# A fused block of attention, state-space groups and routing: new orders in attention, moved set-up at the stage seams, realigned buffers

**Profile.** The page is one execution under the profiler, slowest core; times in us unless marked ns, Lnnn a source line. Parts: engine busy times, 40 slices in busy tenths (PEclk is TensorE's granted clock), DMA queues, the critical chain, the costliest instruction groups (busy, mean ns, idle before and its releaser), DMA issues. The chain is left out here.

```text
span 3559.2 us, 79867 instructions
## 1 busy us (share of the span) xinstructions
PE 3271.4 (92%) x27964; PEld 1765.9 (50%) x27964; DVE 2847.9 (80%) x4095; ACT 1926.8 (54%) x2907; POOL 840.4 (24%) x604
## 2 busy tenths in 40 slices
PE   6766776699999999999999999999999999999975
PEld 4544554355555555555555555555555555555533
DVE  6878888688787888888877788888888777888878
ACT  5767776555545555555555555555555545555533
POOL 4545553111111112111111111122111111112113
PEclk9888998899999999999999999999999999999987
DMA  2112111432232223223422322233233332422202
GB/s 57 48 56 68 45 43 60 134 103 90 79 114 88 78 84 113 78 84 104 110 89 83 108 90 78 78 108 90 85 89 118 96 83 78 119 78 78 77 22 83
DMA packets 141135, 299.42 MB, mean 84 GB/s; under 512 B 15008, under 2 KB 60704, under 8 KB 131872
## 3 DMA queue, kind: packets, MB, share of 16 engines
q1 hardware_dynamic: 138912, 290.44, 27.7%
q0 software_dynamic: 2176, 8.39, 0.7%
HBM read 247.93 MB, written 50.86 MB: 84 GB/s over the span
## 5 line engine op out<-in xcount | busy, mean ns | idle before, releaser
L789 PE MATMUL bank<-work 128*128 128x512 f16 x7680 | 1729.4, 380 | 0.0
L789 PEld LDWEIGHTS bank<-work 128*128 128x128 f16 x7680 | 737.2, 99 | 875.1 <-issue 2.4
L1046 DVE SCALAR_TENSOR_TENSOR work<-bank,cw,work 128x488 f32<-128x488 f32 (+2 forms) x1152 | 840.7, 730 | 207.6 <-ACT work L929 137.0
L829 PE MATMUL bank<-work 128*128 128x512 f16 x3120 | 708.0, 380 | 2.4 <-DVE acc L1029 2.4
L934 ACT ACTIVATE work<-work 128x512 f32<-128x512 f32 x384 | 241.7, 629 | 706.8 <-DVE work L1046 706.4
L929 ACT ACTIVATE work<-bank,cb,cw 128x512 f32<-128x512 f32 x384 | 297.4, 775 | 598.6 <-PE bank L789 598.6
L272 POOL TENSOR_TENSOR work<-work 128x896 f16<-128x896 f32 x72 | 153.7, 2135 | 1796.6 <-ACT work L267 1796.6
L829 PEld LDWEIGHTS bank<-work 128*128 128x128 f16 x3120 | 305.9, 98 | 329.3 <-issue 6.4
L1059 DVE TENSOR_TENSOR_SCAN work<-work,eye 128x512 f32<-128x512 f32 x256 | 402.4, 1593 | 0.0
L1029 DVE SCALAR_TENSOR_TENSOR acc<-bank,work,acc 128x512 f32 x260 | 194.0, 746 | 215.1 <-PE bank L829 215.0
L1052 DVE TENSOR_TENSOR work<-bank,dt_tok 128x512 f32<-128x512 f32 x256 | 175.3, 685 | 89.0 <-PE bank L853 89.0
(11 more groups left out here) (146 smaller groups left out, 3571.1 us busy)
## 6 DMA issues: line engine op xcount, KB each, us to landing
work<-in_w_all SPq DMA_DIRECT2D x154, 448.0 KB, 4.4
work<-xt SPq DMA_DIRECT2D x64, 1024.0 KB, 4.8
work<-da SPq DMA_DIRECT2D x128, 512.0 KB, 7.0
w_split<-work SPq DMA_DIRECT2D x72, 320.0 KB, 7.1
work<-w_split SPq DMA_DIRECT2D x24, 512.0 KB, 4.3
wo_split<-work SPq DMA_DIRECT2D x72, 128.0 KB, 7.5
acc<-in_x SPq DMA_DIRECT2D x32, 256.0 KB, 3.3
work<-w_split SPq DMA_DIRECT2D x8, 1024.0 KB, 5.8
```

What stands on the lines that cost most here:

```text
L789: mm = pe.matmul(b[:, :], w_g[:, w_part, n, k, :], xT[:, par, x_part, k, :], start=s == 0, stop=s == len(steps) - 1)
L829: mm = pe.matmul(bank[6 + q % 2][:, :], yn[:, y_part, t, q * P:(q + 1) * P], w_o[:, w_part, t, :], start=s == 0, stop=s == len(steps) - 1)
L1046: dve.scalar_tensor_tensor(out=o[:, :, s:], in0=h[:, :, 0:SEQ - s], scalar=cw[:, bass.ds(i, 1), tap], in1=o[:, :, s:], op0=ALU.mult, op1=A ...
```

**Old kernel.**

| what | value |
|---|---|
| time before, median of 3 (lowest to highest) | 3559.23 us (3556.74 to 3559.4) |
| the profiled execution | 3560.95 us, span 3559.2 us |
| PE / DVE / ACT / POOL busy | 3271.4 / 2847.9 / 1926.8 / 840.4 us (92 / 80 / 54 / 24%) |
| projections (L789), 128x512 float16 | 7680 matmuls, 1729.4 us |
| output products (L829), 128x512 float16 | 3120 matmuls, 708.0 us |
| mean granted TensorE clock | 0.963 |

**Reference program.**

```python
x = x + xattn(layernorm(x), ctx, ctx, mask)   # 32 heads of 16, 8 key heads, 128 context rows
x = x + mamba(layernorm(x), in_proj_w, conv_weight, conv_bias, dt_bias, A_log, D, norm_weight, out_proj_w)
x = x + ffn(layernorm(x), router_weight, router_bias, expert_bias)

# xattn: probs = softmax(q k^T / sqrt(16) + mask); out = probs v
# mamba: gate, hbc, dt = split(h @ in_proj_w.T); xBC = silu(conv4(hbc))
#   dt_p = softplus(dt + dt_bias); dA = exp(-exp(A_log) dt_p)
#   state = state * dA + (dt_p x) B^T;  y = state C + D x   (scan over 64 tokens)
#   out = (rmsnorm_per_group(y) * norm_weight * silu(gate)) @ out_proj_w.T
# ffn: scores = softmax(h @ router_w.T + router_b); top 8 of 64
#   out = h * sum(top) + top_scores @ expert_bias
```

**Patch.** Attention: the work of two neighbouring halves is interleaved in another order on each engine (pe_values is taken apart into pe_turn_probs and pe_weigh), and the reduction goes in two operations of 8 heads each; GpSimd now subtracts the first 8 heads and VectorE the last 8. Seams: x is loaded ahead of the constants, the barriers b_go and c_go are replaced by waits for single results, the buffers of the group stage are cleared at the start, and the first tile of the second stage is normalized within the last attention turn. In the last stage the normalization goes from VectorE to ScalarE, with a shift made on GpSimd. The buffers of the group stage are laid out anew; the weights w_g start at word 18240 of the work tensor, before at 18225.

```diff
-        def dve_softmax(dve, i, half):
+        def dve_low(dve, i, half):
+
             dve.wait_ge(a_masked.sem, a_masked.at(i, 4 * half + 4))
-            dve.tensor_reduce(low[:, half, :], prob[:, half, :, :].rearrange("p g (h t) -> p (g h) t", t=T_CTX),
-                              AX_X, ALU.min).then_inc(a_max.sem, 1)
-            dve.wait_ge(a_max.sem, a_max.at(i, half + 1))
+            for part in range(2):
+                dve.tensor_reduce(low[:, half, 8 * part:8 * part + 8], heads_of(half, part), AX_X, ALU.min).then_inc(a_max.sem, 1)
+
+        def dve_subtract(dve, i, half):
+            dve.wait_ge(a_max.sem, a_max.at(i, 2 * half + 2))
+            heads = heads_of(half, 1)
+            dve.tensor_tensor(heads, heads, low[:, half, 8:16].unsqueeze(2).broadcast_to([P, 8, T_CTX]), ALU.subtract) \
+                .then_inc(a_sub.sem, 1)
+
+        def pool_subtract(pool, i, half):
+            pool.wait_ge(a_max.sem, a_max.at(i, 2 * half + 1))
             heads = heads_of(half, 0)
-            dve.tensor_tensor(heads, heads, low[:, half, 0:8].unsqueeze(2).broadcast_to([P, 8, T_CTX]), ALU.subtract) \
-                .then_inc(a_sub.sem, 1)
-
-        def pool_subtract(pool, i, half):
-            pool.wait_ge(a_max.sem, a_max.at(i, half + 1))
-            heads = heads_of(half, 1)
-            pool.tensor_tensor(heads, heads, low[:, half, 8:16].unsqueeze(2).broadcast_to([P, 8, T_CTX]), ALU.subtract) \
+            pool.tensor_tensor(heads, heads, low[:, half, 0:8].unsqueeze(2).broadcast_to([P, 8, T_CTX]), ALU.subtract) \
                 .then_inc(a_psub.sem, 1)
-        def act_exp(act, i, half):
-            for part, ready in enumerate((a_sub, a_psub)):
-                act.wait_ge(ready.sem, ready.at(i, half + 1))
-                heads = heads_of(half, part)
-                act.activation(heads, heads, ACT.Exp, scale=-1.0).then_inc(a_exp.sem, 1)
-
-
-
-        def pe_values(pe, i, half, par, first=False, middle=None):
-            def turn_probs(m):
+        def act_exp(act, i, half, part):
+            if part == 0:
+                act.wait_ge(a_psub.sem, a_psub.at(i, half + 1))
+            else:
+                act.wait_ge(a_sub.sem, a_sub.at(i, half + 1))
...
@@ -495,16 +489,16 @@
                 .then_inc(a_res.sem, 1)
-        SQUARES, SPLITS = 1, 5
-
-        def a_turns(engine, turn, between=None):
+        SQUARES, SPLITS = 1, 6
+
+        def a_turns(engine, turn):
             turn(0, 0, 0, first=True)
             turn(1, 0, 1)
-            with engine.Fori(SQUARES, SPLITS) as r:
+            with engine.Fori(SQUARES, SQUARES + 4) as r:
                 for par in range(2):
                     turn(2 * r + par, r, par, square=(r - SQUARES) * 2 + par, tile=r - SQUARES)
-            if between is not None:
-                between()
...
         used[0] = 0
-        cv = view(3, TOK)
+        w_o = halves(view(2, 4, DM // 2))
         bc = view(2, TOK)
         xs = view(4, TOK)
         yn = halves(view(2, 4, TOK // 2))
+        gs0 = view(4, TOK)
+        cv = view(3, TOK)
         sq = view(TOK)
-        w_o = halves(view(2, 4, DM // 2))
+        assert used[0] >= b_end
+        y = view(4, TOK)
+        gs = (gs0, view(4, TOK))
+        ones = view(P)
         y_max = view(8)
         wo_u = view(1)
         rs = view(4)
-        y = view(4, TOK)
         ms = view(4)
         rr = view(4)
-        ones = view(P)
-        gs = view(2, 4, TOK)
-
-        used[0] = max(used[0], b_end)
+        used[0] = C_STAGE
+
         q_buf = view(UNIT)
         p_buf = view(UNIT)
         p_half = halves(view(2, UNIT // 2))
         sums = view(2 * TILES)
         bound = view(8)
         o_fac = view(4)
-        c_free = used[0]
+        assert used[0] <= C_FREE
+        used[0] = C_FREE
         w_g = halves(view(2, CT + GATES, KT * P // 2)).rearrange("p s n (k c) -> p s n k c", k=KT)
         xT = halves(view(2, 2, KT, TOK // 2))
         da = view(4, HG * SEQ)
@@ -730,6 +727,7 @@
         dtx = view(4, 4 * P)
         c_end = used[0]
         ones_ab = da[:, 3, 0:P]
+        b_xh = da
...
-        def d_dve_norm(dve, n, par, late=True):
-            dve.wait_ge(d_rp.sem, d_rp.at(n, 1))
-            if late:
-                dve.wait_ge(d_sc.sem, d_sc.at(n - 2, 4))
+        def d_act_norm(act, n, par, first=False):
+            act.wait_ge(d_rp.sem, d_rp.at(n, 3))
+            if not first:
+                act.wait_ge(d_sc.sem, d_sc.at(n - 2, 4))
+            act.sem_inc(stand, 1)
             for q in range(4):
-                dve.tensor_scalar(d_xh[:, par, q, :], acc[:, d_slot(n) * 4 + q, :], d_mv[:, q, 0:1], d_rstd[:, q:q + 1],
-                                  ALU.subtract, ALU.mult).then_inc(d_xn.sem, 1)
+                act.activation(d_xh[:, par, q, :], acc[:, d_slot(n) * 4 + q, :], ACT.Identity, scale=d_rstd[:, q:q + 1],
+                               bias=d_shift[:, 1, q:q + 1]).then_inc(d_xn.sem, 1)
...
+            pool.wait_ge(d_rp.sem, d_rp.at(n, 1))
+            pool.sem_inc(stand, 1)
+            pool.tensor_tensor(d_shift[:, 0], d_mv[:, :, 0], d_rstd, ALU.mult).then_inc(d_rp.sem, 1)
+            pool.wait_ge(d_rp.sem, d_rp.at(n, 2))
+            pool.sem_inc(stand, 1)
+            pool.tensor_tensor(d_shift[:, 1], d_zero, d_shift[:, 0], ALU.subtract).then_inc(d_rp.sem, 1)
...
-            for dst, src in ((ident[:, :], ident_in), (parity[:, :], parity_in), (eye[:, :], eye_in),
-                             (cw[:, :, :], conv_w), (cb[:, :], conv_b), (dsk[:, :], d_skip), (nw[:, :], norm_w),
+            load_x(sp, 0, first=True)
+            load_ctx(sp, 0, 0, first=True)
+            for dst, src in ((ident[:, :], ident_in), (parity[:, :], parity_in),
                              (maskb[0:SEQ, :], mask), (maskb[SEQ:P, :], mask)):
                 sp.dma_start(dst, src).then_inc(consts_in, 16)
-            load_x(sp, 0, first=True)
-            load_ctx(sp, 0, 0, first=True)
             load_x(sp, 1)
             load_ctx(sp, 1, 1, first=True)
+            for dst, src in ((eye[:, :], eye_in), (cw[:, :, :], conv_w), (cb[:, :], conv_b), (dsk[:, :], d_skip),
+                             (nw[:, :], norm_w)):
+                sp.dma_start(dst, src).then_inc(more_in, 16)
...
-            def turn(i, r, par, first=False, late=False, last=False, square=None, split=None, tile=None):
-                if not first:
-                    pool_residual(pool, i - 1, 1)
+            def turn(i, r, par, first=False, late=False, last=False, square=None, split=None, tile=None, total=False):
                 if not late:
                     pool_rstd(pool, i + 2)
                 pool_subtract(pool, i, 1)
+                if not first:
+                    pool_residual(pool, i - 1, 1)
+                if not last:
+                    pool_subtract(pool, i + 1, 0)
+                else:
+                    b_pool_rstd(pool, 0)
+                pool_residual(pool, i, 0)
                 if not late:
                     pool_values(pool, i + 2, par, r + 1)
-                pool_residual(pool, i, 0)
-                if not last:
-                    pool_subtract(pool, i + 1, 0)
                 if split is not None:
                     pool_low(pool, split)
...
-            pool.wait_ge(b_tk.sem, b_tk.at(TILES - 1, 1))
-            pool.wait_ge(b_sp.sem, b_sp.at(TILES - 1, 4))
-            pool.wait_ge(b_da.sem, b_da.at(TILES - 1, 16))
-            for par in range(2):
-                pool.wait_ge(b_st[par].sem, b_st[par].at(TILES // 2 - 1, 16))
-            pool.memset(y, 0.0).then_inc(c_xd.sem, 4)
-            pool.memset(w_o.bitcast(F32), 0.0).then_inc(c_init.sem, 1)
-            pool.memset(wo_u, 1.0).then_inc(c_init.sem, 1)
-            pool.memset(ones, 1.0).then_inc(c_init.sem, 2)
-            pool.wait_ge(c_init.sem, 4)
-            pool.sem_inc(c_go, 5)
             with pool.Fori(0, G) as g:
...
+
+            def turn(i, r, par, first=False, late=False, last=False, square=None, split=None, tile=None, total=False):
+                if not first:
+                    act_copy_probs(act, i - 1, 1, 0)
+                    act_copy_probs(act, i - 1, 1, 1)
+                act_exp(act, i, 0, 0)
                 if not last:
                     act_front_x(act, i + 1)
-                act_copy_probs(act, i, 0, first, middle=None if last else lambda: act_front_k(act, i + 1))
-                act_outT(act, i, 0)
-                act_exp(act, i, 1)
-                if not late:
-                    act_norm(act, i + 2)
-                act_copy_probs(act, i, 1)
-                act_outT(act, i, 1)
+                if not first:
+                    act_outT(act, i - 1, 1)
+                act_exp(act, i, 0, 1)
+                act_copy_probs(act, i, 0, 0, first)
                 if not last:
-                    act_exp(act, i + 1, 0)
+                    act_front_k(act, i + 1)
+                act_copy_probs(act, i, 0, 1, first)
                 if square is not None:
```

(193 more changed lines are left out.)

50 lines of the change are left out of this document (23 added, 27 removed).

**Predicted.** Each stage is bound by whichever engine runs without a gap, TensorE in the group stage. Gains of 42 (attention) + 8 + 13 (seams) + 5 (start) + 20 (last stage) = 88 us take 3559 to 3471 us, between 3430 and 3512.

**Outcome.** Faster: a run takes 2.2% less time than it did.

The changed kernel takes 3481.45 us, median of four runs (3479.89 to 3483.36), against 3559.32 us. The ratio is 0.9783, with a 95% interval of 0.9766 to 0.98: faster by 2.2%, and within the range that was given. Its profiled execution took 3483.36 us, with a span of 3481.3 us.

The account below looks back on a forecast made before the run.

Parts of the forecast that it names:

- Attention, forecast 42 us: Attention stage: new order makes scores half a pair ahead; half of about 100 us idle goes, 42 us net won.
- 6 us for the extra reductions: Attention: two reductions instead of one add an instruction 64 times, an estimated 6 us.
- The even address, forecast nothing: Group stage, TensorE's two large products: odd and even word offsets cost the same, 225 against 227 ns; priced at nothing.
- The last stage, forecast 20 us: Last stage: ScalarE takes normalization from full VectorE; with GpSimd's small steps and the router chain, 20 us over eight tiles.
- The start and the seams, forecast 26 us: Loading x first brings first transposes forward 5 us; statistics moved ahead return 8; clearing moved to the start 13.
- The way to the other side: Attention: longer TensorE queue between score products makes VectorE wait 3 us or more per pair; near 3575 us; slower 0.04.

**Why the total came out near the forecast, and which terms were off.**

**The main cause.** The kernel got 77.9 us shorter by its profile (3559.2 to 3481.3 us), and the largest part of it, 29.7 us, is attention, where the new order of the work on the engines brings the scores forward. VectorE's wait for them fell from 77.0 to 21.2 us. In the changed kernel with a single reduction, and the halves divided as before, the wait was 21.6 us and attention 518.0 us. So the new order, with the little of the rest that falls into this stage, gives 541.7 - 518.0 = 23.7 us, and the two reductions a further 6.0 us on top of it. The two reductions alone, in the old order, made the kernel 35 us slower (3592.95 us). The next part is the seams and the start, 5.9 + 8.3 + 13.2 = 27.4 us, then the last stage with 12.9 us, the group stage with 5.0 us and the second stage with 2.9 us. These parts are told apart by where in the trace they lie; except for the address, no run took one of them back alone.

**Attention, forecast 42 us, measured 29.7.** The forecast took VectorE as the engine that sets the pace, half of its idle time (about 100 us) as the prize, and 6 us for the extra reductions (which leaves 44 us; it counted 42). The prize was sized about right, though no row stood behind the half or the 6 us: VectorE's idle time in the stretch fell by 54.2 us, from 92.1 to 37.9, nearly all of it waits for scores. The term that failed is the growth of VectorE's own work, 24.5 us in place of 6. The reductions account for 4.2 us of it. Another 18.4 us are the subtractions, whose count and size did not change: 1402 ns in the mean before, 1689 ns after. VectorE and GpSimd do not run them side by side. Before, both were released by one reduction; in most of the pairs VectorE's started a moment earlier, and GpSimd's took 2.94 us instead of 1.90 us:

```profile
391.57 1.23 DVE L393 TENSOR_TENSOR work<-work,small 128x1024 f32<-128x1024 f32 x1
391.62 2.94 POOL L399 TENSOR_TENSOR work<-work,small 128x1024 f32<-128x1024 f32 x1 [1.15 <-DVE small L389]
```

After, GpSimd is released by the first half of the reduction and VectorE comes second. One such pair from the trace after:

```profile
519.61 1.90 POOL L403 TENSOR_TENSOR work<-work,small 128x1024 f32<-128x1024 f32 x1 [3.15 <-DVE small L392]
...
520.69 1.90 DVE L397 TENSOR_TENSOR work<-work,small 128x1024 f32<-128x1024 f32 x1
```

GpSimd ends at 521.51 us and VectorE at 522.59 us, 1.08 us later, so VectorE did most of a subtraction of 1.23 us after GpSimd's end, and most of the 0.8 us before that was waiting that the profile counts as work. Either way round the two take 2.98 or 2.99 us together, from the first start to the last end. In the other half of each turn, where VectorE's output step lies in between, it starts late enough to lose little (1.26 us in the subtraction at 391.62 us). The wait moved from the engine with time to spare to the one that sets the pace. The Trainium skill states this on the page "SBUF — State Buffer", section "Who interferes with whom": a VectorE instruction with two SBUF inputs contends with a GpSimd instruction that reads SBUF, and issue order decides which of the two is held up. These traces agree, in both directions: 2.94 us in place of 1.90 on GpSimd when VectorE starts first, 1.90 us in place of 1.23 on VectorE when GpSimd does.

**The even address, forecast nothing, measured 5.6 us alone.** The forecast compared means: 225 ns for a projection from an odd word, 227 ns for an output product from an even one. The means were over runs of unlike length: projections come in runs of 12, 24 and 48 back to back, output products in runs of 12 and 24, and each run has an end of its own in its time. The trace of the kernel before had the right comparison in it, two runs of 12:

```profile
2027.26 2.75 PE L829 MATMUL bank<-work 128*128 128x512 f16 x12
2029.85 2.78 PE L789 MATMUL bank<-work 128*128 128x512 f16 x12
```

Over 7680 matmuls the difference came to 16.0 us of busy time: the projections took 1729.4 us from word 18225, 1736.1 us from 18239, 1727.2 us from 18238, and 1713.4 and 1713.1 us from 18240 and 18228. So it takes a multiple of four words, 16 bytes, and not just an even one. With only the address changed, the kernel before went from 3558.79 to 3553.19 us, and with the address of the changed kernel one word lower that one took 12.5 us more. Not all of the 16 us came back. They are a sum of single durations, which overlap within a run: TensorE's busy time in the group stage fell from 2722.3 to 2710.8 us with the address alone, and to 2711.0 us in the changed kernel. The stage got 9.0 us shorter with the address alone, but 5.0 us in the changed kernel, where TensorE now waits 6.3 us for ScalarE's results ahead of the transposes in the groups; it had not waited there before, and why it does is open.

The Trainium skill says on the page "SBUF — State Buffer", section "Specifications (TRN2)", that SBUF has lines of 16 bytes and that each crossing to a new line costs something. The five addresses agree in so far as both multiples of 16 bytes give the lowest time (1713 us); why three words past one cost more than one or two (1736 us against 1729 and 1727) they do not tell. No run shows the mechanism, or whether it is the weights or the moving data, as both moved together.

**The last stage, forecast 20 us, measured 12.9.** Taking the normalization from VectorE did free it (28.2 us in 100), but the chain through the router then waits at ScalarE. Per tile, ScalarE's normalization comes ahead of the exponential in its queue, and VectorE waits for that. Of one tile in the trace after:

```profile
3410.61 2.93 ACT L1262 ACTIVATE work<-acc,work 128x512 f32 x4 [1.97 <-POOL work L1392]
...
3413.44 0.40 ACT L1370 ACTIVATE work<-work 128x256 f32<-128x256 f32 x1
...
3413.88 0.42 DVE L1276 TENSOR_REDUCE work<-work 128x4 f32<-128x256 f32 x1 [3.95 <-ACT work L1370]
```

L1262 is the normalization, L1370 the exponential and L1276 the sum over it. VectorE's idle time ahead of that sum is 22.4 us in 100 us, most of the 28.2 us that it had been relieved of, and TensorE still waits 24.5 us in 100 us for the normalized tiles, before 34.0. That is read from the trace; no run took the normalization back.

**The start and the seams, forecast 26 us, measured 27.4.** These terms (5, 8 and 13 us) came out at 5.9, 8.3 and 13.2 us, each within a microsecond. One reason did not hold: the seam before the groups was to be held by the store of dA, but TensorE's last 5.97 us there wait for ScalarE's sum of squares of the weights, which waits 2.98 us for its own load. The second stage gained 2.9 us that nobody had counted.

**The way to the other side.** A longer TensorE queue between two score products was to make VectorE wait 3 us more per pair. It did not: the wait fell from 2.4 to 0.7 us per pair (77.0 and 21.2 us over 32), as the score products now stand further ahead of their use in TensorE's queue. TensorE's two longest waits in 150 us are now for ScalarE's normalization of x (L314), 16.5 us in three waits, and for VectorE's output step (L480), ahead of the product with the values, 16.4 us in ten:

```profile
PE bank L332 <- ACT work L314: 16.5, 3, 5.6
PE bank L442 <- DVE work L480: 16.4, 10, 2.8
```

**How near the total is.** The errors are -12 us (attention), +5 (group stage), -7 (last stage) and +4 (start, seams and second stage), and add up to -10 us of a forecast of 88. They cancel in part: the gains in the group stage and in the second stage, which the forecast had at nothing, hide part of what attention and the last stage fell short of, and to that extent the nearness of the total is luck.

**What to carry to other kernels.**

Where two engines share a step, ask which of them will start first once the order changes: the one that comes second pays, and that should be the engine with idle time. Compare the rate of two groups of matmuls by runs of the same length, and not by the mean of the group; and start the operands of long products at multiples of 16 bytes, which gave the lowest time at both such addresses here. Relieving a full engine brings back only what the chain behind it lets through, so look at what stands ahead of the next step in the queue that takes the work over.

**What the runs showed of the hardware.**

A float16 product of 128x512 depends on where its operands begin in SBUF. A run of 48 took 10.63 us from word 18225, and 10.53 us from word 18240. The five addresses tried order themselves by their position modulo four words: 1713 us for all 7680 products at both multiples of four, 1729 and 1727 us one and two words past one, 1736 us three words past. Weights and moving data moved together.

```profile
2003.81 10.63 PE L789 MATMUL bank<-work 128*128 128x512 f16 x48
```

```profile
2026.54 10.53 PE L787 MATMUL bank<-work 128*128 128x512 f16 x48
```

A subtraction on VectorE and one on GpSimd, both with their data in SBUF, run for the most part one after the other though each engine shows itself busy: 1.23 and 2.94 us when VectorE is first, 1.90 and 1.90 us when GpSimd starts 1.08 us ahead of VectorE. The mean duration of an instruction on these two engines therefore holds waiting that no idle column shows.
